# Multi-head latent attention layer with a mixture of experts: rope products of two attention steps made in two halves of TensorE's rows, last weights begun behind the first attention output's load

## The edit

The rope keys are loaded into both halves of the partitions instead of one (the zeros are gone), and the rope queries of the head are copied by a DMA from the half in which they were computed to the other half (A_QD). Scores are issued for two steps at a time, at every even step: nope of the first (K = 128), nope of the second, then rope of the first in rows 0 to 63 and rope of the second in rows 64 to 127, into the two PSUM banks. The v products of a step are issued in that step and not one later. The table that spreads the projection pieces over the steps is unchanged. The 12th block of the output weights moved to the late loads, and the late loads begin at the third query group of the last head, behind the arrival of the two first blocks read back from attn_spill; two instead of three blocks of x are loaded ahead there. The wait for the last expert weights (va) is apart and later.

```diff
+A_QD = 23552
...
...
@@
 
 
 def ow_at(k):
-    return A_OW + 2048 * k if k < 12 else 33792 + 2048 * (k - 12)
+    if k == 11:
+        return 93184
+    return A_OW + 2048 * k if k < 11 else 33792 + 2048 * (k - 12)
 
 
 def build():
@@
                     e.wait_ge(S["set_rdy"], 1)
                     sync_load_kr(e, 0)
                     sync_load_kr(e, 1)
+            sync_copy_qr(e, 0)
             for h in range(NH):
                 if 1 <= h < NH - 1:
                     e.wait_ge(S["s_pe"], NS * h)
@@
                         "(i p) v -> p i v", p=128)
                     e.dma_start(dst, B(A_AT + 512 * (n % NAT), 512).rearrange(
                         "p (i v) -> p i v", v=128)).then_inc(S[f"at_st{n % NAT}"], 16)
+                    if qg == 2 and h + 1 < NH:
+                        sync_copy_qr(e, h + 1)
                     if n == 4 * (NH - 1):
                         e.wait_ge(S["pj_ev"], G_BASE[NH])
                         for b in range(NAT):
@@
                         for c in range(NA):
                             sync_load_at(e, c)
                         e.wait_ge(S["at_in0"], 16)
-                        for c in range(3):
+                        for c in range(2):
                             sync_load_x(e, c)
             for b in range(NAT):
                 e.wait_ge(S[f"at_st{b}"], 16 * len(range(b, 4 * NH, NAT)))
-            for c in range(3, NX):
+            for c in range(2, NX):
                 sync_load_x(e, c)
             for i in range(NTC + 3):
                 if i + NA < NTC:
@@
             if b == 0:
                 for g in range(4):
                     e.wait_ge(S[f"kr_st{g}"], 16 * (h // 2 + 1))
-            e.dma_start(B(A_KR + 2048 * b, 2048, 64 * b, 64 * b + 64),
-                        kr_spill[64 * h:64 * h + 64, :]).then_inc(S[f"kr_in{b}"], 16)
+            for p0 in (0, 64):
+                e.dma_start(B(A_KR + 2048 * b, 2048, p0, p0 + 64),
+                            kr_spill[64 * h:64 * h + 64, :]).then_inc(S[f"kr_in{b}"], 16)
+        def sync_copy_qr(e, h):
+            p0 = 64 * (h % 2)
+            e.wait_ge(S["pj_ev"], place(2 * (h // 2), "qr") + 1)
+            e.dma_start(B(A_QD, 2048, 64 - p0, 128 - p0),
+                        B(A_QR + 2048 * ((h // 2) % 2), 2048, p0, p0 + 64)).then_inc(
+                S["qd_in"], 16)
 
         def sync_load_at(e, c):
 
@@
             pool_load_head(e, 0)
             e.wait_ge(S["u_pe"], len(UNITS))
             pool_load_head(e, 1)
-            for k in range(12):
+            for k in range(11):
                 e.dma_start(B(ow_at(k), 2048), ow[128 * k:128 * (k + 1), :]).then_inc(
                     S["wow"], 16)
             for h in range(NH):
@@
                         dg = B(A_P + 512 * (st % NP) + 128 * r, 128)
                         e.tensor_tensor(dg, dg, B(O_KEEP, 128), ALU.mult).then_inc(
                             S["mask_rdy"], 1)
-                    if h == NH - 1 and j == 4 * qg + 3 and qg != 1:
-                        pool_load_last(e, max(0, qg - 1))
+                    if h == NH - 1 and j == 4 * qg + 3 and qg >= 2:
+                        pool_load_last(e, qg - 2)
 
         def pool_load_last(e, part):
 
             if part == 0:
                 e.wait_ge(S["pj_pe"], G_BASE[NH])
+                for c in range(NA):
+                    e.wait_ge(S[f"at_in{c}"], 16)
                 e.dma_start(B(P_WR, 512), wrt).then_inc(S["wffn"], 16)
-                for k in range(12, 16):
+                for k in range(11, 16):
                     e.dma_start(B(ow_at(k), 2048), ow[128 * k:128 * (k + 1), :]).then_inc(
                         S["wow"], 16)
                 return
-            off, src = (P_UA, ua) if part == 1 else (P_VA, va)
-            for k in range(2):
-                e.dma_start(B(off + 4096 * k, 4096), src[:, 4096 * k:4096 * (k + 1)]).then_inc(
-                    S["wffn"], 16)
+            for off, src, sem in ((P_UA, ua, "wffn"), (P_VA, va, "wva")):
+                for k in range(2):
+                    e.dma_start(B(off + 4096 * k, 4096), src[:, 4096 * k:4096 * (k + 1)]).then_inc(
+                        S[sem], 16)
 
         def pool_load_block(e, n):
 
@@
             for h in range(NH):
                 for n in range(NS):
                     st = NS * h + n
-                    if st + 1 < NS * NH:
-                        pe_scores(e, st + 1)
+                    if n % 2 == 0 and st + 2 < NS * NH:
+                        pe_scores(e, st + 2)
                     for piece in FILL[h][n]:
                         pe_proj(e, *piece)
                     if st == NS * (NH - 1) + AT_STEP:
                         e.wait_ge(S["pj_ev"], G_BASE[NH])
                         pe_at_transposes(e, 0)
-                    if st >= 1:
-                        pe_pv(e, st - 1)
-            pe_pv(e, NS * NH - 1)
+                    pe_pv(e, st)
 
             e.wait_ge(S["wow"], 256)
             for i in range(NTC + 3):
@@
 
             if i < NTC:
                 e.wait_ge(S["ta_ev"], 2 * (i + 1))
-            if i == 1:
-                e.wait_ge(S["wffn"], 16 * 5)
+            if i == 3:
+                e.wait_ge(S["wva"], 32)
             for g in range(4):
                 if g == 3 and i + 1 < NTC:
                     pe_at_transposes(e, i + 1)
@@
                 if g == 2 and 1 <= i <= NTC:
                     c = i - 1
                     e.wait_ge(S["t2_ev"], 2 * (c + 1))
+                    if c == 0:
+                        e.wait_ge(S["wffn"], 16 * 3)
                     if c >= 1:
                         e.wait_ge(S["z_rdy"], c)
                     h2t = P_H2T + 2048 * (c % 2)
@@
                                  start=(k == 0), stop=(k == size - 1), skip_group_check=True)
                 else:
                     rope, t = divmod(k, 4)
-                    ones = O_ONE + 32 * (1 + b) if rope and kind == "nq" else O_ONE
+                    ones = O_ONE + 32 * (1 + b) if rope else O_ONE
                     m = e.matmul(PB(bank, 0, 512, 32 * t, 32 * t + 32), B(ones, 32),
                                  B(A_SQ + 2048 * rope + 512 * t, 512), start=(rope == 0),
                                  stop=(rope == 1), skip_group_check=True)
@@
                 m.then_inc(S["pj_pe"], 1)
 
         def pe_scores(e, st):
             h, n = divmod(st, NS)
-            qg, j, r = STEPS[n]
             b = h % 2
             if n == 0:
                 e.wait_ge(S["pj_ev"], ready(h))
-            if st >= 2:
-                e.wait_ge(S["exp_act"], st - 1)
-            o, w = 128 * r, 512 - 128 * r
-            q0 = 512 * qg + o
-            e.matmul(PB(st % 2, o, w), B(A_KN + 2048 * b + 128 * j, 128),
-                     B(A_QN + 2048 * b + q0, w), start=True, stop=False, skip_group_check=True)
-            e.matmul(PB(st % 2, o, w), B(A_KR + 2048 * b + 128 * j, 128),
-                     B(A_QR + 2048 * ((h // 2) % 2) + q0, w), start=False, stop=True,
-                     skip_group_check=True).then_inc(S["s_pe"], 1)
+                e.wait_ge(S["qd_in"], 16 * (h + 1))
+            for half in range(2):
+                qg, j, r = STEPS[n + half]
+                if st >= 2:
+                    e.wait_ge(S["exp_act"], st + half - 1)
+                o, w = 128 * r, 512 - 128 * r
+                e.matmul(PB(half, o, w), B(A_KN + 2048 * b + 128 * j, 128),
+                         B(A_QN + 2048 * b + 512 * qg + o, w), start=True, stop=False,
+                         skip_group_check=True)
+            for half in range(2):
+                qg, j, r = STEPS[n + half]
+                o, w = 128 * r, 512 - 128 * r
+                q = A_QR + 2048 * ((h // 2) % 2) if half == b else A_QD
+                p0 = 64 * half
+                e.matmul(PB(half, o, w), B(A_KR + 2048 * b + 128 * j, 128, p0, p0 + 64),
+                         B(q + 512 * qg + o, w, p0, p0 + 64), start=False, stop=True,
+                         skip_group_check=True).then_inc(S["s_pe"], 1)
 
         def pe_pv(e, st):
             h, n = divmod(st, NS)
@@
             e.drain()
             e.memset(B(O_ONE + 32, 32, 0, 64), 1.0)
             e.memset(B(O_ONE + 64, 32, 64, 128), 1.0)
-            e.memset(B(A_KR, 2048, 64, 128), 0.0)
-            e.memset(B(A_KR + 2048, 2048, 0, 64), 0.0)
             e.memset(strided_cols(AB, A_V + 128, 16, 132, 1), 1.0)
             e.memset(strided_cols(AB, A_V + 2112 + 128, 16, 132, 1), 1.0).then_inc(
                 S["set_rdy"], 1)
@@
             m.then_inc(S["pj_ev"], 1)
             for h in range(NH):
                 if num == place(h, "kn"):
-                    e.wait_ge(S[f"kr_in{h % 2}"], 16 * (h // 2 + 1))
+                    e.wait_ge(S[f"kr_in{h % 2}"], 32 * (h // 2 + 1))
                     if h >= 1:
                         e.wait_ge(S["pj_pe"], place(h - 1, "nq") + 1)
                     dve_squares(e, A_KN + 2048 * (h % 2), A_KR + 2048 * (h % 2))
```

(3 more changed lines are left out.)

## The computation

```python
# x: (8, 2048, 2048) float32; 16 heads, 128 nope + 64 rope numbers in q and k, 128 in v
x = x + attn(layernorm(x))
x = x + ffn(layernorm(x))

def attn(h):
    q = rmsnorm(h @ q_a_w) @ q_b_w                  # latent 1536 -> 16 * (128 + 64)
    kv_raw = h @ kv_a_w                             # latent 512, then 16 * 64 rope numbers
    kv = rmsnorm(kv_raw[..., :512]) @ kv_b_w        # 16 * (128 + 128)
    k = concat([kv[..., :128], k_rope], -1); v = kv[..., 128:]
    probs = softmax(where(causal, q @ k.T / sqrt(192), min))
    return concat_heads(probs @ v) @ o_w

def ffn(h):                                         # 32 experts of rank 16, the best 2 count
    g = softmax(h @ Wr.T) * top2_mask; g = g / (g.sum() + 1e-8)
    out = einsum(g, h @ U, V)
    return out * (0.9 + 0.2 * (g @ sigmoid(attr @ Wa)))
```

## Where the time went without the edit

| what | value |
|---|---|
| time, median of 3 (lowest to highest) | 1571.75 us (1570.13 to 1738.28) |
| profiled execution: its own time, span of its slowest core | 1572.02 us, 1570.5 us |
| granted clock, mean of each core | 0.988 to 0.992 |
| PE busy | 1494.2 us (95%) |
| granted clock in tenths, slice 30 of 40 (others 9) | 7 |
| ACT busy | 570.6 us (36%) |
| DVE busy | 656.9 us (42%) |
| nope score matmuls (L775) | x640, 223.2 us, mean 349 ns |
| rope score matmuls (L777) | x640, 223.2 us, mean 349 ns |
| exp (L1173) | x640, 394.3 us, mean 623 ns |
| chain that ended last | PE 91%, DMA 3%, DVE 2%, issue 2% |

### One profiled run, no edit

How to read it: one execution, slowest core, us unless ns; L and a number is a source line. 1 busy time by engine, 2 the same in 40 slices (tenths; PEclk the granted TensorE clock), 3 DMA queues, 4 the chain that set the end, 5 groups by cost and what they waited for, 6 DMA issues and landing times.

```text
span 1570.5 us, 29696 instructions; the slowest of 8 cores (1560.0 to 1570.5 us)
## 1 busy us (share of the span) xinstructions
PE 1494.2 (95%) x10321; PEld 801.5 (51%) x10321; DVE 656.9 (42%) x1241; ACT 570.6 (36%) x963; POOL 237.9 (15%) x404
## 2 busy tenths in 40 slices
PE   3899999999899999999999999999959999999997
PEld 2444444444455555555555555555525555555553
DVE  5752222211434444434443434443403444554554
ACT  3442111100045555555555555555642222222221
POOL 0122343100221211121211121211120000000000
PEclk9999999999999999999999999999979999999999
DMA  9740221243752121021211112110096022332322
GB/s 231 227 95 1 40 37 33 60 93 79 124 101 45 38 42 31 19 48 35 48 32 20 40 38 45 38 33 14 18 157 213 28 102 100 135 125 84 128 81 108
DMA packets 62381, 116.43 MB, mean 74 GB/s; under 512 B 37664, under 2 KB 41888, under 8 KB 55712
## 3 DMA queue, kind: packets, MB, share of 16 engines
q0 software_dynamic: 12336, 38.94, 15.3%
q1 hardware_dynamic: 49904, 75.58, 14.6%
HBM read 124.09 MB, written 29.36 MB: 98 GB/s over the span
## 4 chain that ended last, share of the span: by engine, by line
PE 91%; DMA 3%; DVE 2%; issue 2%; ACT 1%; DVEq 1%; SPq 0%; POOL 0%; ACTq 0%; POOLq 0%
PE PS L542 21%; PE PS L753 16%; PE PS L662 14%; PE PS L797 7%; PE PS L775 7%; PE PS L777 7%; PE PS L712 4%; PE PS L747 4%; PE PS L677 3%; PE PS L742 3%; DMA attn_spill<-AB 1%; PE PS L759 1%; PE PS L640 1%; PE PS L687 1%; DMA AB<-attn_spill 1%
## 5 line engine op out<-in xcount | busy, mean ns | idle before, releaser
L1173 ACT ACTIVATE AB<-PS,AF 128x512 bf16<-128x512 f32 (+3 forms) x640 | 394.3, 623 | 327.0 <-PE PS L777 321.3
L542 PE MATMUL PS<-AB 128*128 128x512 bf16 x1536 | 338.0, 383 | 5.2 <-ACT AB L1068 5.2
L753 PE MATMUL PS<-AB 128*128 128x512 bf16 x1152 | 309.5, 379 | 0.7 <-DVE AB L993 0.5
L542 PEld LDWEIGHTS PS<-AB 128*128 128x128 bf16 x1536 | 150.9, 99 | 190.0 <-issue 14.2
L797 PE MATMUL PS<-AB 128*128 128x129 bf16 x2176 | 229.9, 221 | 2.6 <-POOL AB L474 2.1
L797 PEld LDWEIGHTS PS<-AB 128*128 128x128 bf16 x2176 | 166.7, 98 | 125.7 <-issue 19.6
L662 PE MATMUL PS<-AB 128*128 128x512 bf16 x1024 | 230.3, 379 | 0.0
L775 PE MATMUL PS<-AB 128*128 128x512 bf16 (+3 forms) x640 | 223.2, 349 | 5.3 <-ACT AB L1173 3.0
L777 PE MATMUL PS<-AB 128*128 128x512 bf16 (+3 forms) x640 | 223.2, 349 | 0.0
L474 POOL TENSOR_TENSOR AB<-AB 128x128 bf16<-128x128 bf16 x256 | 119.0, 466 | 423.5 <-ACT AB L1173 422.3
L753 PEld LDWEIGHTS PS<-AB 128*128 128x128 bf16 x1152 | 109.7, 98 | 114.3 <-issue 8.3
(11 more groups left out here) (103 smaller groups left out, 1153.7 us busy)
## 6 DMA issues: line engine op xcount, KB each, us to landing
AB<-x SPq DMA_DIRECT2D x17, 1024.0 KB, 7.6
AF<-x SPq DMA_DIRECT2D x15, 1024.0 KB, 7.9
AB<-wab POOLq DMA_DIRECT2D x24, 512.0 KB, 5.8
out<-AB SPq DMA_DIRECT2D x9, 1024.0 KB, 3.9
AB<-ow POOLq DMA_DIRECT2D x16, 512.0 KB, 22.7
attn_spill<-AB SPq DMA_DIRECT2D x64, 128.0 KB, 2.0
AB<-attn_spill SPq DMA_DIRECT2D x16, 512.0 KB, 5.9
AB<-qbn POOLq DMA_DIRECT2D x16, 384.0 KB, 7.0
```

The source lines that it names most:

```text
L542: m = e.matmul(PB(2 + u % NU), B(weight_at(n) + 128 * k, 128), B(O_LN1 + 2048 * k + 512 * g, 512), start=(k == 0), stop=(k == 15), skip_gr ...
L753: m = e.matmul(PB(bank), B(w + 128 * k, 128), B(O_QLAT + 2048 * k + 512 * part, 512), start=(k == 0), stop=(k == size - 1), skip_group_che ...
L1173: e.activation(B(A_P + 512 * (st % NP) + o, w), PB(st % 2, o, w), ACT.Exp, bias=F(F_NB + h % 2, 1), scale=SCALE).then_inc(S["exp_act"], 1)
```

## Expected

The prediction took TensorE, 95% busy, to bound the kernel where the change acts. It summed -2 us (rope pairs), +9 us (last head) and -17.5 us (late loads) to about -10 us: 1562 us, range 1512 to 1608.

## On the chip

The kernel now needs 5.7% more time.

| kernel | time, median (lowest to highest) |
|---|---|
| before | 1571.36 us (1570.13 to 1738.28, 4 runs) |
| changed | 1660.24 us (1659.41 to 1662.23, 4 runs) |

The ratio is 1.057, with a 95% interval of 1.0556 to 1.0584: 89 us slower.

A forecast was written before the change was run, and what follows sets the result against it.

The forecast's parts named there:

- The step that failed: In the heads before the last, projection pieces cover the longer loop between scores and exp, so nothing is added there.
- Row halves: Rope matmuls run together in pairs: 2 us gained, the middle between 17 us gained and 13 us lost.
- Pairs in the last head: Last head: two steps take about 2.0 us instead of 1.58, some 0.45 us for each of 20 pairs, 9 us added.
- Late loads: First read-back: 14.5 us wait and 4 us of lower clock go, 1 us weight wait may come; -17.5 us.
- The rival: Full array drains, about 0.35 us a pair, and uncovered exps at head ends give 1620 us; chance 0.25 of over 2% slower.

## Review

### Why the prediction was wrong

The forecast was 1562 us in a range of 1512 to 1608, 10 us less than before, as a sum of three terms: -2 us by the rope products in two halves of TensorE's rows, +9 us by the longer loop between scores and exps in the last head, -17.5 us by loading the last weights later. The kernel took 1660.24 us, 89 us more than the 1571.36 us of before. The direction was wrong, and the time is outside the range.

**The main cause, which the forecast did not have.** ScalarE computes the next head's softmax bound (the bias of that head's exps) at a fixed place in its order, behind the exp of step 34 of the 40 steps of a head. With scores issued two steps at a time, that exp can run before TensorE has made the last sum that the bound is computed from. So ScalarE waits there 2.0 us in each of 15 heads with the exp of step 35 behind it, TensorE waits 2.1 us for that exp, and in most heads the clock is then at its lower level for 3.4 us, 1.4 us more. Before, ScalarE waited 0.55 us a head at this place and the clock stayed at 1.00. With only the bound moved two exps later (and VectorE's step behind it), the changed kernel took 1611.96 us: 48 of the 89 us. The converse shows it too: the kernel before, with its bound taken two exps earlier and nothing else, took 1628.92 us, 56 us more than the 1572.58 us beside it.

**The step that failed** is the one that put nothing on the 15 heads with projections, since the projection pieces between the scores would cover the longer loop between scores and exp. In the middle of a head they do: hardly any wait appears there. But I compared sums of times and did not follow what else stands in ScalarE's order between the two exps of a pair. These heads grew by 87 us on core 5. TensorE's nope products waited 47 us for exps in them, 31 us of it at step 37 of the heads, behind the bound, where all of it was 1.5 us before.

**Row halves.** The forecast took -2 us, the middle between -17 (a price for the change of matmul shape only on the way back to whole rows) and +13 (a price both ways). Both are paid: 0.10 us into the half-array shape and 0.11 us back, so that a full pair costs 0.42 us instead of 0.43, and pairs with narrow steps lose. By the starts of matmuls on core 5 of the changed kernel this makes +11 us over the 15 heads with projections. With whole-row rope products, still in pairs, the changed kernel was 24 us faster (1636.68 us), and 19 us faster on top of the moved bound (1592.53 against 1611.96). The 19 us are the cleaner figure: in those two kernels the clock stays at 1.00 from the second head to the 15th. The 24 us have a part of the clock in them, since the lower clock followed the wait in only 7 to 9 heads with whole rows and in 12 or 13 with halves. Of the 19 us, some 8 are not explained by the changes of shape. The longer way to the exps is a part of it, seen in the last head as 2.26 us for a pair against 2.15, and I have not split it further. The term was mis-sized: the middle of two bounds was no finding, and the row it rested on (0.09 us in and 0.12 us out for the group of 32-column matmuls) already pointed to "both".

**Pairs in the last head.** Forecast +9 us, by 2.0 us for two steps. They take 2.15 us with whole and 2.26 us with half rows, against 1.58 before. The last head takes 42.7 to 43.6 us with paired whole-row products and the moved bound, 44 to 47 us with halves, and 32.6 us in the old order with the same loads: +10 us, and +11 to +14 us with halves. Right in mechanism and nearly in size. The same loop at the seam of two heads was not in the sum: a middle head takes 1.2 us more than before with paired whole-row products and the moved bound, which makes 18 us in 15 heads, and 13 us of it show as longer waits of nope products for exps (14.3 against 1.5 us on core 5).

**Late loads.** Forecast -17.5 us: 14.5 us of waiting for the first attention outputs read back and 4 us of lower clock would go, and 1 us of waiting for weights would come. The kernel before with only the later loads took 1572.57 us, no gain, though its last head was 18 us shorter on core 5 (50.5 to 32.6) and 12 to 19 us on the others. Behind that head TensorE waited 7.3 us for the output weights and 6.9 us for a later read-back, with the lower clock at each (core 4). I had read the price of the old wait rightly on core 5, and mis-sized the new ones at 1 us. In the changed kernel, whose last head is longer, only the wait for a read-back is left, 4.6 us on core 5.

**The rival** had the right sign, and in part by luck. It priced a full drain of the array at each change of shape, 0.35 us a pair, and exps that no pieces cover at head ends, and came to 1620 us. The measured price is 0.21 us a pair, so its largest term was too high, and it was still 40 us short, since it did not have the wait for the bound.

Of the 89 us, then: 48 by the bound's wait and the clock behind it, 19 by the row halves, and 22 left for the issue in pairs together with the rest of the change. The first two were measured as kernels. The 22 us are the difference between the kernel with both edits (1592.53 us) and the one before (1570.73 us beside it). No run has the issue in pairs alone. How its loss and the removed read-back wait offset each other in it is read from the trace of core 5: +20 us in the heads with projections, -7 in the last one, +4 behind it.

### What to carry to other kernels

When an engine's work is issued earlier or in larger batches, go through the fixed order of every engine that it feeds: a small side job placed "two steps after its input" can now stand before its input, and blocks all that is behind it. A comparison of busy sums does not show this; walk one head's seam in the timeline, engine by engine. A pair of half-height products between whole-array matmuls gives back what it saves, 0.21 us of 0.21. Whether several pairs in a row pay the two changes only once, no run here tried. And a load begun later to clear the way for another must be followed to its own first use.

### What the runs showed of the hardware

A single idle stretch of 2.1 us in a 50 us head was followed by 3.4 us at the lower of the two clock levels (0.5 of full speed), which cost 1.4 us in the changed kernel and 1.7 us in the kernel before with the bound two exps earlier, about two thirds of the wait again. It came in 12 or 13 of the 15 heads on the cores of the changed kernel and in 13 to 15 in the other. With whole-row rope products waits of the same length were followed by it in only 7 to 9 heads; why is not shown. With the bound moved later, idle stretches before nope products were 1.6 us at most in these heads (core 5), and the clock stayed at 1.00 from the second head to the 15th. The Trainium skill, in "TensorE: Matmul & The Clock Gate", section "HAM oscillation — how this bites in real kernels", tells of a TensorE that falls back after waits on DMA; here the trace shows the same after waits of 2.1 us for ScalarE.

Two 64-row products on the two halves of the rows started 3 ns apart (844.969 and 844.972 us on core 3 of the changed kernel), and the next whole matmul began 0.32 us behind them, where two products one after the other take 0.43 us. So they ran side by side, and what is above the 0.21 us of one is the change of shape.
